# Graph layers on one core: the inner product with the bias point as one-column TensorE products, a first half-sweep that waits bank by bank, and transposes in two epilogues

### What does this kernel compute?

```python
h = jnp.maximum(_layernorm(x, axis=-1), 0.0)
# layer 0, all norms and sums along a row of 128
mx = h @ weight.T
res = proj(tanh(|mx| / |h| * artanh(|h|)) * mx / |mx|)
hyp_bias = proj(expmap0(bias))
# mobius_add(res, hyp_bias): x2 = sum(res*res), y2 = sum(hyp_bias*hyp_bias)
xy = jnp.sum(res * hyp_bias, -1, keepdims=True)
num = (1 + 2*xy + y2) * res + (1 - x2) * hyp_bias
h = proj(num / (1 + 2*xy + x2*y2))
xt = logmap0(h)
support_t = adj @ xt
h = proj(expmap0(support_t)); xt = relu(logmap0(h)); h = proj(expmap0(xt))
x = x + h
# layers 1 to 3 follow: swish, in/out messages, nearest neighbours
```

### Which lines change?

The inner product of each row of mx with the bias point is taken from the transposed rows instead: the weights times the bias point, summed along a row, give one column (`bw`), and TensorE multiplies each of the 16 transposed tiles of a half with it, one column each, into the bank that its last quarter fills afterwards; VectorE copies the 16 columns out first. VectorE takes the squares of h for both halves (ScalarE took the second). The operand is reported quarter by quarter, and the first half-sweep's first tile waits for one quarter ahead of each bank. The two "ball" epilogues transpose instead of multiplying with the identity.

```diff
--- before.py
+++ after.py
@@ -63,7 +63,7 @@
 
 
 KINDS = ["enter", "none"] + [s[3] for s in SWEEPS]
-WEIGHT = {"ball": "ident", "swish": "swish", "swish_norm": "swish", "columns": "out",
+WEIGHT = {"swish": "swish", "swish_norm": "swish", "columns": "out",
           "rows": "in", "embed": "embed", "fold": "last", "last": "last"}
 
 YT, NAT, NEARS = ([f"{n}{q}" for q in range(4)] for n in ("yT", "nat", "near"))
@@ -75,17 +75,20 @@
 STEPS = {
     "enter": {
         "v": [n + "0" for n in NORM_V] + [n + "1" for n in NORM_V]
-        + ["hT_00", "hT_10", "hT_20", "hT_30", "hh0", "hh_sum0", "hT_01", "hT_11", "hT_21", "hT_31"]
-        + ["mb0", "mb_sum0", "mb1", "mb_sum1", "floor", "h_clip"]
+        + ["bw_part", "bw"]
+        + ["hT_00", "hT_10", "hT_20", "hT_30", "hh0", "hb0", "hh_sum0", "hT_01", "hT_11", "hT_21", "hT_31",
+           "hh1", "hb1", "hh_sum1", "floor", "h_clip"]
         + ["h_" + n for n in ARTANH_V]
         + ["hn_inv", "arg", "arg2", "cap", "mx_inv", "q", "q_sq", "x2", "xy", "xy1", "top", "left", "x2y2",
            "den", "den_floor", "den_inv", "top_q", "a", "c", "ax2", "cxy", "m_half", "m_part", "cc", "m_sum",
            "m_guard", "m_floor", "m_clip"]
-        + ["m_" + n for n in ARTANH_V] + ["m_inv2", "m_scale", "a_out", "c_out", "out0", "out1"],
+        + ["m_" + n for n in ARTANH_V] + ["m_inv2", "m_scale", "a_out", "c_out"]
+        + [f"out_{q}{h}" for h in range(2) for q in range(4)],
         "a": ["std0", "h_00", "h_10", "h_20", "h_30", "std1", "h_01", "h_11", "h_21", "h_31",
-              "mx_sq0", "hh1", "mx_sq1", "norms", "h_ln", "tanh", "m_norm", "m_ln"]
+              "mx_sq0", "mx_sq1", "norms", "h_ln", "tanh", "m_norm", "m_ln"]
         + [f"cb_{q}{h}" for h in range(2) for q in range(4)],
-        "p": [f"{n}_{q}{h}" for h in range(2) for n in ("hT", "mx") for q in range(4)]},
+        "p": [f"{n}{h}" for h in range(2)
+              for n in ("hT_0", "hT_1", "hT_2", "hT_3", "mx_0", "mx_1", "mx_2", "hb", "mx_3")]},
     "none": {"v": [], "a": [], "p": []},
     "ball": {
         "v": ["s_sum", "relu_sum", "s_floor", "s_inv", "s_scale", "u_norm", "u_floor", "u_inv", "u_scale",
@@ -250,6 +253,7 @@
         ball_bias = sb("ball_bias", [P, P])
         bias["ball"] = ball_bias
         bb = sb("bb", [P, 8])
+        bw = sb("bw", [P, 1])
         stats = sb("stats", [P, NK, 6])
         SMALL = 37
         sm = sb("sm", [P, SMALL, NK])
@@ -385,7 +389,7 @@
 
             half = g // (NG // 2)
             if s < 2:
-                wait(eng, "v", 0, f"out{half}")
+                wait(eng, "v", 0, f"out_{g % (NG // 2)}{half}")
                 return
             e = OPERAND_OF[s - s % 2] + half + 2
             who, name = OPERAND[KINDS[e]]
@@ -688,13 +692,10 @@
                             did(0, f"h_{k % HK // QUARTER}{h}", ins)
                 steps.own()
                 for h in range(2):
-                    if h == 1:
-                        for _ in square_sums(0, "hh1", by_tile(sink(2)), half_of(rows, 1), half_of(w(9), 1)):
-                            pass
                     for _ in square_sums(0, f"mx_sq{h}", by_tile(sink(h)), nat(h), half_of(w(10), h), repeat(0),
                                          lambda q: wait(act, "p", 0, f"mx_{q}{h}")):
                         pass
-                wait(act, "v", 0, "hh_sum0")
+                wait(act, "v", 0, "hh_sum1")
                 did(0, "norms", nc.scalar.activation(sm[:, 11:13, :], sm[:, 9:11, :], ACT.Sqrt))
                 wait(act, "v", 0, "h_clip")
                 logs(w(14), "h_")
@@ -920,17 +921,19 @@
                     for _ in norm_stats(0, range(h * HK, (h + 1) * HK), lambda i: half_of(w(i), h), iter(()), str(h)):
                         pass
                 pad = [flat(half_of(operand[0], h)) for h in range(2)]
+                dve.wait_ge(mix_in, 32)
+                did(0, "bw_part", nc.vector.tensor_tensor(pad[0][:, 0:P], weights["ball"][:], ball_bias[:], ALU.mult))
+                did(0, "bw", row_sum(bw[:], pad[0][:, 0:P]))
                 for h in range(2):
                     for q, cols in enumerate(BANKS):
                         wait(dve, "p", 0, f"hT_{q}{h}")
                         did(0, f"hT_{q}{h}", nc.vector.tensor_copy(work[:, h, cols], acc(h)[:, cols]))
-                    if h == 0:
-                        did(0, "hh0", nc.vector.tensor_tensor(by_tile(pad[0]), half_of(rows, 0), half_of(rows, 0), ALU.mult))
-                        did(0, "hh_sum0", row_sum(half_of(w(9), 0), by_tile(pad[0])))
-                for h in range(2):
-                    wait(dve, "a", 0, f"mx_sq{h}")
-                    did(0, f"mb{h}", nc.vector.tensor_tensor(by_tile(pad[h]), nat(h), per_feature(ball_bias), ALU.mult))
-                    did(0, f"mb_sum{h}", row_sum(half_of(w(13), h), by_tile(pad[h])))
+                    wait(dve, "a", 0, f"h_3{h}")
+                    did(0, f"hh{h}", nc.vector.tensor_tensor(by_tile(pad[h]), half_of(rows, h), half_of(rows, h), ALU.mult))
+                    wait(dve, "p", 0, f"hb{h}")
+                    did(0, f"hb{h}", nc.vector.tensor_copy(half_of(w(13), h), ps[:, 4 * h + 3, 0:HK]))
+                    did(0, f"hh_sum{h}", row_sum(half_of(w(9), h), by_tile(pad[h])))
+                wait(dve, "a", 0, "mx_sq1")
                 wait(dve, "a", 0, "norms")
                 did(0, "floor", nc.vector.tensor_scalar(sm[:, 11:13, :], sm[:, 11:13, :], MIN_NORM, None, ALU.max))
                 did(0, "h_clip", nc.vector.tensor_scalar(w(14), w(11), CLIP, None, ALU.min))
@@ -981,7 +984,8 @@
                         n_ = h * HK + k
                         ins = nc.vector.scalar_tensor_tensor(operand[0][:, n_, :], nat(h)[:, k, :], sm[:, 31, n_:n_ + 1],
                                                              by_tile(flat2(work))[:, n_, :], ALU.mult, ALU.add)
-                    did(0, f"out{h}", ins)
+                        if k % QUARTER == QUARTER - 1:
+                            did(0, f"out_{k // QUARTER}{h}", ins)
 
             def add_rows(half, src, scale, when, ready=None, done=None):
 
@@ -1226,8 +1230,11 @@
                 half = e % 2
                 wait(pe, "a", e, f"yT{q}")
                 for k in range(q * QUARTER, (q + 1) * QUARTER):
-                    ins = nc.tensor.matmul(nat(half)[:, k, :], by_tile(yT)[:, k, :], weights[WEIGHT[KINDS[e]]][:],
-                                           start=True, stop=True, skip_group_check=True)
+                    if KINDS[e] == "ball":
+                        ins = nc.tensor.transpose(nat(half)[:, k, :], by_tile(yT)[:, k, :], weights["ident"][:])
+                    else:
+                        ins = nc.tensor.matmul(nat(half)[:, k, :], by_tile(yT)[:, k, :], weights[WEIGHT[KINDS[e]]][:],
+                                               start=True, stop=True, skip_group_check=True)
                 steps.did(e, f"nat{q}", ins)
 
             def flat_squares(h):
@@ -1317,6 +1324,12 @@
                     steps.did(0, f"hT_{q}{h}", ins)
                 for q in range(4):
                     wait(pe, "v", 0, f"hT_{q}{h}")
+                    if q == 3:
+                        for k in range(HK):
+                            ins = nc.tensor.matmul(ps[:, 4 * h + 3, k:k + 1], by_tile(work[:, h, :])[:, k, :], bw[:],
+                                                   start=True, stop=True, skip_group_check=True)
+                        steps.did(0, f"hb{h}", ins)
+                        wait(pe, "v", 0, f"hb{h}")
                     for k in range(q * QUARTER, (q + 1) * QUARTER):
                         ins = nc.tensor.matmul(nat(h)[:, k, :], by_tile(work[:, h, :])[:, k, :], weights["ball"][:],
                                                start=True, stop=True)
@@ -1326,9 +1339,9 @@
             for s, (mat, half, src, kind) in enumerate(SWEEPS):
                 if s >= LAST:
                     break
-                if s < 2:
-                    wait(pe, "v", 0, f"out{s}")
-                else:
+                if s == 1:
+                    wait(pe, "v", 0, "out_31")
+                if s >= 2:
                     who, name = PSUM_READ[KINDS[s]]
                     wait(pe, who, s, name)
 
@@ -1349,6 +1362,8 @@
                         parts = ((x_hi, tile_lo), (x_hi, tile_hi), (x_lo, tile_hi))
                     for j, (w, tile) in enumerate(parts):
                         for b in range(4):
+                            if s == 0 and t == 0:
+                                wait(pe, "v", 0, f"out_{b}0")
                             ins = nc.tensor.matmul(ps[:, 4 * half + b, :], w, tile[:, b * BANK:(b + 1) * BANK],
                                                    start=(t == 0 and j == 0), stop=True, skip_group_check=True)
                     ins.then_inc(tile_done, 1)
```

### Where does the old version spend its time?

The page is one execution under the profiler, slowest core; times in us unless marked ns, Lnnn a source line. Parts: engine busy times, 40 slices in busy tenths (PEclk is TensorE's granted clock), DMA queues, the critical chain, the costliest instruction groups (busy, mean ns, idle before and its releaser), DMA issues.

```text
span 1730.2 us, 19433 instructions
## 1 busy us (share of the span) xinstructions
PE 1631.0 (94%) x6698; PEld 1208.7 (70%) x6698; DVE 1348.9 (78%) x1153; ACT 1131.2 (65%) x1335; POOL 158.3 (9%) x202
## 2 busy tenths in 40 slices
PE   3499898999999999999999999999999999989988
PEld 3277686778878786878787787878776767744444
DVE  6687888878888888888888888888699999841122
ACT  7777977877777878777766777766565555532222
POOL 0000000000000000000000000000002100027774
PEclk9699999999999999999999999999999999999999
DMA  5298896989889898999898997978101122269876
GB/s 187 93 381 331 319 384 224 341 320 354 329 329 352 318 369 314 376 327 375 308 345 311 335 344 280 373 271 326 39 0 49 55 73 67 67 254 356 304 251 201
DMA packets 76301, 460.02 MB, mean 266 GB/s; under 512 B 9344, under 2 KB 19008, under 8 KB 22080
## 3 DMA queue, kind: packets, MB, share of 16 engines
q1 hardware_dynamic: 71600, 450.36, 70.4%
q0 software_dynamic: 4096, 8.40, 1.5%
q10 hardware_dynamic: 528, 0.26, 0.1%
HBM read 454.75 MB, written 4.19 MB: 265 GB/s over the span
## 4 chain that ended last, share of the span: by engine, by line
PE 65%; DVE 13%; POOL 7%; ACT 6%; issue 5%; DMA 4%; POOLq 0%; ACTq 0%; DVEq 0%; SPq 0%
PE ps L1352 49%; POOL operand L1215 6%; DVE lo L898 5%; PE ps L1289 3%; PE ps L1267 3%; PE ps L1269 3%; PE ps L1268 3%; PE ps L1229 2%; PE ps L1271 2%; DMA raw<-adj_t 2%; DVE sm L1117 2%; DVE sm L1115 2%; ACT hi L658 1%; DVE res L993 1%; ACT operand L576 1%
## 5 line engine op out<-in xcount | busy, mean ns | idle before, releaser
L898 DVE TENSOR_TENSOR lo<-raw,hi 128x2048 fp32r<-128x2048 f32 x345 | 789.4, 2291 | 149.9 <-PE ps L1352 105.7
L1352 PE MATMUL ps<-hi,split_x 128*128 128x512 f32 x2896 | 721.0, 391 | 0.0
L1352 PEld LDWEIGHTS ps<-hi,split_x 128*128 128x128 f32 x2896 | 545.7, 188 | 118.7
L658 ACT CAST hi<-raw 128x2048 fp32r<-128x2048 f32 x230 | 437.9, 1913 | 161.1 <-DMA raw<-adj_t 142.1
L1352 PE MATMUL ps<-lo,split_x 128*128 128x512 f32 x1448 | 406.0, 402 | 23.0 <-DVE lo L898 20.1
L1352 PEld LDWEIGHTS ps<-lo,split_x 128*128 128x128 f32 x1448 | 258.2, 188 | 113.6 <-issue 52.2
L655 ACT ACTIVATE hi<-raw 128x2048 fp32r<-128x2048 f32 x123 | 235.6, 1916 | 72.2 <-DMA raw<-adj 37.0
L1289 PE MATMUL ps<-raw,operand 128*128 128x512 f32 x472 | 206.8, 592 | 4.1 <-DMA raw<-adj_t 2.5
L1289 PEld LDWEIGHTS ps<-raw,operand 128*128 128x128 f32 x472 | 88.9, 190 | 108.7 <-issue 105.2
L1101 DVE TENSOR_TENSOR operand<-operand 128x256 f32<-128x256 f32 x32 | 13.7, 428 | 154.0 <-ACT operand L728 154.0
L728 ACT ACTIVATE operand<-operand,near_w 128x128 f32<-128x128 f32 x128 | 40.9, 389 | 140.1 <-DMA operand<-rows,sm 140.0
(11 more groups left out here) (213 smaller groups left out, 1315.2 us busy)
## 6 DMA issues: line engine op xcount, KB each, us to landing
raw<-adj_t SPq DMA_DIRECT2D x354, 1024.0 KB, 5.1
raw<-adj SPq DMA_DIRECT2D x64, 1024.0 KB, 5.1
kept<-adj_t SPq DMA_DIRECT2D x5, 1024.0 KB, 9.3
operand<-rows,sm POOLq DMA_INDIRECT x128, 4.1
out<-res SPq DMA_DIRECT2D x8, 256.0 KB, 4.4
rows<-operand SPq DMA_DIRECT2D x7, 256.0 KB, 6.3
rows<-operand ACTq DMA_DIRECT2D x1, 256.0 KB, 13.7
ball_bias<-b_ball SPq DMA_DIRECT2D x1, 64.0 KB, 3.0
```

The lines of the kernel that those rows point to most:

```text
L658: nc.scalar.copy(hi[:, n % HI, :], tile).then_inc(hi_ready, 1)
L898: nc.vector.tensor_tensor(lo[:, n % LO, :], loaded(s, t), hi[:, n_hi % HI, :].bitcast(F32), ALU.subtract).then_inc(lo_ready, 1)
L1352: ins = nc.tensor.matmul(ps[:, 4 * half + b, :], w, tile[:, b * BANK:(b + 1) * BANK], start=(t == 0 and j == 0), stop=True, skip_group_che ...
```

### How fast was the old version?

| | us |
|---|---|
| median of 3 runs | 1725.04 (1722.79 to 1725.92) |
| profiled execution | 1732.07 |
| its span | 1730.2 |
| PE busy | 1631.0 (94%) |
| DVE busy | 1348.9 (78%) |
| ACT busy | 1131.2 (65%) |
| granted TensorE clock, mean | 0.983 |

### What was expected?

A serial VectorE and ScalarE chain bounds the kernel before the first half-sweep, TensorE later. Inner product 4.3, sweep start 3.2 and epilogues 1.5 sum to 9.0 us saved: 1716 us, range 1710.5 to 1721.5.

### Did it help?

New time over old: 0.9971, so close to no change.

The changed kernel takes 1722.54 us (median of 13 runs, 1718.58 to 1726.58), the kernel before, measured beside it, 1726.64 us (13 runs). The ratio is 0.9971 with a 95% interval of 0.9961 to 0.9982: faster by about 5.0 us (1726.64 x 0.0029; the two medians lie 4.1 us apart), where 9.0 us was forecast. The median lies just above the range that was given (1710.5 to 1721.5).

A forecast was written before the change was run, and what follows sets the result against it.

The forecast's parts named there:

- the entry: Serial stretch before the first half-sweep: moving the inner product to TensorE gains 2.5 to 5.5 us, say 4.3.
- longer products: Before the first half-sweep: with full-length column products the first floor comes at about 43.5 us instead of about 40.5.
- the two small weight steps: Before the first half-sweep: two small added steps for the weights cost 0.5 us.
- the forecast's own bound: Sets of 16 column products: half to all of the full products' 3.84 us (second half) and 5.96 us (first).
- The clock: TensorE around the first half-sweep's start: 0.50 while idle, 0.66 at 66 to 74 us, 1.00 after; should rise earlier.
- The strongest slower case: Before the first half-sweep: column products of 5.96 us each set, floor near 47.5, kernel 1727 us; chance of slower 0.03.
- Its second half: First sweeps, if the floor is near 47.5 us: transfers rather than TensorE pace them, so no other gain survives.
- The bank-by-bank start: Start of the first half-sweep: no wait for all four quarters, first ready about 62.4 instead of 66.17; 3.7, less slips 3.2 us.
- The epilogues: Two ball epilogues: transposes at 1.91 us per half instead of 3.73 save 3.7 us for both; 1.5 counted.
- The discount: Ball epilogues: saving cut from 3.7 to 1.5 us because TensorE waits a little later for VectorE's low parts.

### Why the forecast had the direction right and the size wrong

The main cause of the measured 5.0 us (ratio 0.9971) is the sum of two gains and a loss. The first half-sweep starts TensorE 2.66 us after ScalarE begins to scale the rows for the operand, instead of 6.32 us, and the mixing products in two epilogues on TensorE's path fall from 3.73 to 1.91 us each; the new inner product lengthens the entry by 2.0 us, where a gain of 4.3 was forecast. With the inner product put back on VectorE and the other two parts kept, the kernel is 9.3 us faster than before (ratio 0.9946, interval 0.9929 to 0.9963).

**The entry: wrong in sign.** The forecast put the first floor, the step behind the last row sum, at 40.5 us, or 43.5 with longer products. (From 46.29 these are gains of 5.8 and 2.8 us, or 5.3 and 2.3 with 0.5 us for the two small weight steps taken off; the forecast wrote 5.5 and 2.5, a slip of 0.2.) The floor came at 48.64, before the change at 46.29; of these 2.35 us, 0.36 are a later landing of x in that execution, and 2.0 are the entry's. Against 40.5 the entry is 7.8 us too long, and three things failed:

- *The length of the column products: 3.0 us by the forecast's own bound.* They were set at half to all of a full product's time, and the floor at 40.5 took little more than half. A product of one column takes about as long as one of 128: the second set of 16, at full clock, took 3.48 us (0.109 us a record), and 3.59 us (0.112) when each was made 128 columns wide. The 32 weight loads of the second set, which run beside the products, took 3.65 us in both.
- *What stands ahead of the two sets: some 1.4 us.* With the products 128 columns wide, so full length and full clock, the floor came at 45.08, not at 43.5. The two small steps that make the bias column hold TensorE's first product with the weights up by 0.8 us, not 0.5, and the second set starts 0.8 us behind VectorE's copies, because three full quarters stand ahead of it. So even at full clock this part gains 1.4 us over the kernel before, after the start of the statistics is taken off, not 4.3. With one column product for each half in place of sixteen the floor comes at 39.75: the order of the waits was followed rightly in the main, the price of the loop was not.
- *The clock: 3.4 us, a term that the forecast did not have.* It had the clock rise and fall only around TensorE's idle stretch. In the changed kernel it fell from 1.00 to 0.50 just before 32 us, with TensorE busy in 4.00 of the 4.00 us up to there, and stayed low until after 38. The transposes of the second half then took 3.62 us instead of 1.91 and the quarter ahead of them 2.07 instead of 1.16; the last quarter, after a second fall, took 1.86 instead of 1.17. With the products 128 columns wide in the same places, the clock stayed at 1.00 and the floor came 3.4 us earlier. So the narrow products let it fall, and that alone turns a small gain of the entry into a loss.

The Trainium skill, "TensorE: Matmul & The Clock Gate", Part 1, says that "the default state is throttled, and activity releases the throttle". The traces agree in that the same stretch kept 1.00 when its products were 128 columns wide; the busy share alone, 4.00 of 4.00 us in both, did not tell the two apart.

The strongest slower case that was named, column products as long as the first full ones and a floor near 47.5 us, was close on the entry (48.64), but by luck: no set took 5.96 us, they took 4.05 and 3.63, and the clock made up the rest. Its second half, that transfers would then swallow every other gain, did not happen.

**The bank-by-bank start: right.** Forecast 3.2 to 3.7 us. From the first floor to the first sweep product it was 19.88 us before and is 16.23 in the changed kernel, 3.65 us less, and TensorE waits for the operand only once, 17.8 us ahead of the first quarter: the low-clock products fill the time between the quarters. The first product with a low part (a remainder that VectorE splits off an fp32 tile) comes 15.63 us after the first sweep product instead of 16.06, which adds 0.4. Alone on the kernel before, this part gave 4.7 us (ratio 0.9973, 0.9956 to 0.9989).

**The epilogues: mechanism right, size too small.** The forecast had 3.7 us saved on TensorE and counted 1.5, since TensorE waits for VectorE's low parts behind them. Those waits grew from 9.4 to 10.5 us with the transposes alone, while waits for high parts fell from 1.8 to 0.7 us. The next epilogue behind the two came 3.6 us earlier, so up to there the saving was kept. Alone, the transposes gave a ratio of 0.9965 (0.9947 to 0.9982). The discount was the error: waits near a saving are no proof that it is lost.

**The sum.** Minus 2.0 for the entry and 0.4 for the later landing of x, plus 3.65 and 0.4 for the start, plus 3.6 for the epilogues is 5.3 us; the ratio gives 5.0, and the changed kernel's profile is 5.16 us ahead at the start of the last sweeps, 1310 us in. The forecast's 4.3 + 3.2 + 1.5 = 9.0 is off by the entry's 6.3 us and the load's 0.4, of which the epilogues pay back 2.1 and the start 0.9. The agreement is closer than it can be trusted: between 365 and 1315 us the lead in this pair of profiles went from 4.8 to 1.9 and back to 5.2 us while both ran the same code, and with the bank-by-bank start alone it reached 8.6. The sizes are shown up to the epilogue at 365 us, part by part; for the whole run they rest on the ratios. The totals of the two gaining parts alone, 4.7 and 6.0, have intervals of 3 us to either side and cannot tell the tenths apart.

### What carries over to other kernels?

Moving an inner product to TensorE is not cheap for being one column wide: count each product at the time of a full one (its weights are a whole tile, and the loads of 32 took 3.65 us here at either width), and look for what stands ahead of the set and what waits behind it. In a serial stretch look at the granted clock behind the new work as well: here it halved, and the transposes behind it took 3.62 us instead of 1.91. Waits that release a consumer piece by piece paid fully here, where the consumer was slow at its start anyway. And a lead of a few microseconds is best read just behind the stage that made it, as later in the run it wandered by 3 us.

### What did the runs show of the hardware?

- At the full clock 32 records of one-column fp32 products took 3.48 us and 32 of 128 columns 3.59 us.
- TensorE's clock fell to 0.50 in the middle of busy time while one-column products ran, in both kernels that had all of them (just before 32 us in one; over 28 to 32 us the mean was 0.80 in the other), and stayed at 1.00 when they were 128 columns wide. The busy share of the profile was no guide to it.
- A transpose of 128x128 fp32 left one record of about 0.12 us at full clock, 1.91 us for 16; the product with the identity left two, 3.73 us for 16.
- The same code from the last sweeps on took 408.1 to 415.0 us over eight profiles, so two single profiled spans can differ by 7 us with the same code behind them.
